# Feed-forward block: the first quantisation scale found one stage earlier, second step on x on GpSimd, second pass begun tile by tile, and unread products on TensorE between the passes

## What was changed

The tiles of the first scale move out of the feed-forward's memory, so that the maximum, its crossing, the scale, the rounding of x for the first chunk and the loading of the Silu table stand at the end of the first block. From the third chunk on GpSimd does both the rounding step and the subtraction of the magic number, two chunks ahead and between its products, and VectorE clamps in one step instead of two. GpSimd's clearing of the unused half of the last hidden tile is split: the first chunk's part first, the rest after GpSimd's first product. TensorE makes 27 products that nobody reads, 18 after the first pass, 3 and 6 around the crossing of the second maximum. In the second pass chunks 0 and 1 are rounded, clamped and multiplied tile by tile; VectorE rounds tile 0 of chunk 0 and tiles 0 and 1 of chunk 1 itself, ScalarE the rest, and GpSimd rounds two tiles of each of the chunks 3 to 7.

```diff
+                    pe.wait_ge(F["constants"], 2)
+                    pe.wait_ge(S["osum_read"], 2 * NB)
+                    pe.wait_ge(F["top_ready"], 1)
+                    nc.tensor.transpose(osum[0:1, 0, 0:P], top[:, 0:1], ident[:]).then_inc(F["top_turned"], 1)
+                    pe.wait_ge(F["top_found"], 1)
+                    mm(osum[:, 1, 0:1], row[:], lead[:, 0:1]).then_inc(F["top_spread"], 1)
...
                     schedule(act, head, tick, tail)
+
+                    act.wait_ge(F["constants"], 2)
+                    nc.scalar.activation(first[:], magic[:], ACT.Silu)
...
                     schedule(ve, head, tick, tail, chain, 2 * NK + 3 + NG * 3 + NG)

+                    ve.wait_ge(S["amax_ready"], NB)
+                    nc.vector.tensor_reduce(top[:, 0:1], amx[:], AX.X, ALU.max).then_inc(F["top_ready"], 1)
+                    ve.wait_ge(F["top_turned"], 1)
+                    nc.vector.tensor_reduce(lead[:, 0:1], osum[0:1, 0, 0:P], AX.X, ALU.max).then_inc(F["top_found"], 1)
+                    ve.wait_ge(F["top_spread"], 1)
+                    nc.vector.tensor_scalar(scl[:, 0:1], osum[:, 1, 0:1], sig[:, 0:1], 1.0 / QMAX, ALU.mult, ALU.mult
+                                            ).then_inc(F["chain"], 1)
+                    ve.wait_ge(F["chain"], 1)
+                    nc.vector.reciprocal(inv[:, 0:1], scl[:, 0:1]).then_inc(F["inverse_ready"], 1)
+                    ve.wait_ge(F["inverse_ready"], 1)
+                    ve.wait_ge(S["x2T_copied"], CH // L)
+                    nc.vector.tensor_scalar(x2t[:, :, 0:CH], x2t[:, :, 0:CH], inv[:, 0:1], MAGIC, ALU.mult, ALU.add
+                                            ).then_inc(F["x_magic"], 1)
+                    nc.vector.tensor_scalar(sga[:], sgu[:], scl[:, 0:1], None, ALU.mult).then_inc(F["scale_ready"], 1)
...
             with nc.Block() as block:
                 @block.gpsimd
                 def _(pool):
-                    nc.gpsimd.memset(magic[:], MAGIC).then_inc(F["constants"], 1)
-                    nc.gpsimd.memset(row[:], 1.0).then_inc(F["constants"], 1)
-                    pool.wait_ge(F["constants"], 2)
-                    nc.gpsimd.memset(hid[ROWS[-1]:P, NI - 1, :], 0.0).then_inc(F["constants"], 1)
-
-                    def magic_of(c):
+                    nc.gpsimd.memset(hid[ROWS[-1]:P, NI - 1, cols(0)], 0.0).then_inc(F["constants"], 1)
+
+                    def round_x(c):
                         v = x2t[:, :, cols(c)]
                         nc.gpsimd.tensor_scalar(v, v, inv[:, 0:1], MAGIC, ALU.mult, ALU.add).then_inc(F["x_magic"], 1)

+                    def whole_x(c):
+                        v = x2t[:, :, cols(c)]
+                        pool.wait_ge(F["x_magic"], c + 1)
+                        nc.gpsimd.tensor_scalar(v, v, unit[:], -MAGIC, ALU.mult, ALU.add).then_inc(F["x_whole"], 1)
+
+                    pool.wait_ge(F["x_magic"], 2)
                     pool.wait_ge(F["constants"], 3)
-                    pool.wait_ge(F["inverse_ready"], 1)
                     for c in range(NC):
-                        if 0 < c < NC - 1:
-                            magic_of(c + 1)
                         for t in range(1, NI, 2):
                             r = ROWS[t]
                             pool.wait_ge(F["ups_ready"], of(c, t))
                             nc.gpsimd.tensor_tensor(hid[0:r, t, cols(c)], ups[0:r, t // 2, :],
                                                     sil[0:r, t % 3, :], ALU.mult).then_inc(F["odd_ready"], 1)
+                            if c == 0 and t == 1:
+                                pool.wait_ge(F["odd_ready"], 1)
+                                nc.gpsimd.memset(hid[ROWS[-1]:P, NI - 1, CH:], 0.0).then_inc(F["constants"], 1)
+                                pool.wait_ge(F["constants"], 4)
+                            if c < NC - 2 and t < NI - 1:
+                                (round_x if t == 1 else whole_x)(c + 2)
+
+                    pool.wait_ge(F["inverse_ready"], 2)
+                    pool.wait_ge(F["tile_ready"], 2 * NI)
+                    stand(pool)
+                    for c in range(3, NC):
+                        v = hid[:, NI - 2:NI, cols(c)]
+                        nc.gpsimd.tensor_scalar(v, v, inv[:, 1:2], MAGIC, ALU.mult, ALU.add).then_inc(F["hid_magic"], 1)

                 @block.scalar
                 def _(act):
-                    act.wait_ge(F["constants"], 2)
-                    nc.scalar.activation(ups[:, 0, 0:1], magic[:], ACT.Silu)
                     act.wait_ge(F["inverse_ready"], 1)
-                    for c in range(2):
-                        v = x2t[:, :, cols(c)]
-                        nc.scalar.activation(v, v, ACT.Identity, bias=magic[:], scale=inv[:, 0:1]
-                                             ).then_inc(F["x_magic"], 1)
+                    v = x2t[:, :, cols(1)]
+                    nc.scalar.activation(v, v, ACT.Identity, bias=magic[:], scale=inv[:, 0:1]
+                                         ).then_inc(F["x_magic"], 1)
                     act.wait_ge(F["scale_ready"], 1)
                     for c in range(NC):
                         for t in range(NI):
@@ -2221,38 +2261,32 @@
                         last.then_inc(F["scaled"], 1)

                     act.wait_ge(F["inverse_ready"], 2)
-                    hid_magic(hid[:, 0:NI // 2, cols(0)], F["hid_halved"])
-                    hid_magic(hid[:, NI // 2:NI, cols(0)], F["hid_magic"])
-                    hid_magic(hid[:, :, cols(1)], F["hid_magic"])
+                    for t in range(1, NI):
+                        hid_magic(hid[:, t, cols(0)], F["tile_magic"])
+                    for t in range(2, NI):
+                        hid_magic(hid[:, t, cols(1)], F["tile_magic"])
+                    hid_magic(hid[:, :, cols(2)], F["rest_magic"])
                     act.wait_ge(F["scale_ready"], 2)
                     for c in range(NC):
-                        if c + 2 < NC:
-                            hid_magic(hid[:, :, cols(c + 2)], F["hid_magic"])
                         scale_down(c)
+                        if c + 3 < NC:
+                            hid_magic(hid[:, 0:NI - 2, cols(c + 3)], F["rest_magic"])

                 @block.vector
                 def _(ve):
-                    done = [0]
+                    done = [1]

                     def link(ins):
                         done[0] += 1
                         ins.then_inc(F["chain"], 1)
                         ve.wait_ge(F["chain"], done[0])

-                    def scale_of(j):
-
-                        ve.wait_ge(F["top_turned"], j + 1)
-                        nc.vector.tensor_reduce(lead[:, j:j + 1], turned, AX.X, ALU.max).then_inc(F["top_found"], 1)
-                        ve.wait_ge(F["top_spread"], j + 1)
-                        link(nc.vector.tensor_scalar(scl[:, j:j + 1], spread, sig[:, j:j + 1],
-                                                     1.0 / QMAX, ALU.mult, ALU.mult))
-                        nc.vector.reciprocal(inv[:, j:j + 1], scl[:, j:j + 1]).then_inc(F["inverse_ready"], 1)
-
-                    nc.vector.tensor_reduce(top[:, 0:1], amx[:], AX.X, ALU.max).then_inc(F["top_ready"], 1)
-                    scale_of(0)
-                    nc.vector.tensor_scalar(sga[:], sgu[:], scl[:, 0:1], None, ALU.mult).then_inc(F["scale_ready"], 1)
-
                     def quantise(c):
+                        if c >= 2:
+                            ve.wait_ge(F["x_whole"], c - 1)
+                            nc.vector.tensor_scalar(xq[:, :, cols(c)], x2t[:, :, cols(c)], -QMAX - 1.0, QMAX,
+                                                    ALU.max, ALU.min).then_inc(F["xq_ready"], 1)
+                            return
                         ve.wait_ge(F["x_magic"], c + 1)
                         nc.vector.tensor_scalar(xq[:, :, cols(c)], x2t[:, :, cols(c)], MAGIC - QMAX - 1.0, MAGIC,
                                                 ALU.max, ALU.subtract).then_inc(F["x_floor"], 1)
@@ -2263,8 +2297,8 @@
                     def largest(c, half):

                         t = half * NI // 2
-                        if c == 0:
-                            ve.wait_ge(F["constants"], 3)
+                        if c < 2:
+                            ve.wait_ge(F["constants"], 3 + c)
                         made(ve, c, t + NI // 2 - 2)
                         made(ve, c, t + NI // 2 - 1)
                         nc.vector.tensor_reduce(hmx[:, half, c:c + 1], hid[:, t:t + NI // 2, cols(c)], AX.XY, ALU.max,
@@ -2288,23 +2322,39 @@
                     largest(NC - 1, 1)
                     ve.wait_ge(F["hid_max"], 2 * NC)
                     nc.vector.tensor_reduce(top[:, 1:2], hmx[:], AX.XY, ALU.max).then_inc(F["top_ready"], 1)
-                    scale_of(1)
+                    ve.wait_ge(F["top_turned"], 2)
+                    nc.vector.tensor_reduce(lead[:, 1:2], turned, AX.X, ALU.max).then_inc(F["top_found"], 1)
```

(111 more changed lines are left out.)

## The program it belongs to

```python
def _act_fake_quant(x, clip_factor):
    scale = sigmoid(clip_factor) * jnp.max(jnp.abs(x)) / QMAX          # over all tokens
    return jnp.clip(round(x / scale), -QMAX - 1.0, QMAX) * scale

xq   = _act_fake_quant(layernorm(h), clip_x[0])                        # 4096 x 256
gate = einsum('bsh,ih->bsi', xq, _weight_fake_quant(w_gate))           # 704 hidden features
up   = einsum('bsh,ih->bsi', xq, _weight_fake_quant(w_up))
hid  = _act_fake_quant(silu(gate) * up, clip_down[0])
out  = h + einsum('bsi,hi->bsh', hid, _weight_fake_quant(w_down))
```

## Baseline

| | |
|---|---|
| time, median of 3 runs (us) | 724.21 (718.51 to 724.63) |
| profiled execution: its own time / its span (us) | 723.84 / 722.1 |
| TensorE, VectorE, ScalarE, GpSimd busy, whole span | 84%, 80%, 53%, 60% |
| 600 to 605 us: TensorE busy (us), granted clock | 1.22, 1.00 |
| 605 to 610 us: TensorE busy, granted clock | 2.02, 0.51 |
| 610 to 615 us: TensorE busy, granted clock | 1.41, 0.50 |
| 645 to 650 us: TensorE, VectorE, ScalarE, GpSimd busy | 4.50, 4.97, 4.30, 3.95 |
| 670 to 675 us: TensorE busy, granted clock | 0.37, 0.84 |
| 675 to 680 us: TensorE busy, granted clock | 0.58, 0.50 |
| 680 to 685 us: TensorE busy, granted clock | 2.76, 0.50 |
| 700 to 705 us: TensorE, VectorE, ScalarE, GpSimd busy | 4.95, 4.92, 5.00, 0.00 |

### One profiled run, no edit

How to read it: one execution, slowest core, us unless ns; L and a number is a source line. 1 busy time by engine, 2 the same in 40 slices (tenths; PEclk the granted TensorE clock), 3 DMA queues, 4 the chain that set the end, 5 groups by cost and what they waited for, 6 DMA issues and landing times. The chain is left out here.

```text
span 722.1 us, 14135 instructions
## 1 busy us (share of the span) xinstructions
PE 608.0 (84%) x4483; PEld 377.7 (52%) x4490; DVE 577.1 (80%) x1051; ACT 382.9 (53%) x729; POOL 434.6 (60%) x475
## 2 busy tenths in 40 slices
PE   4366889898989999998989899998967983898397
PEld 3244646565757566665757566665644442332143
DVE  3576587898888898989898998989849665699786
ACT  1351445454555556464555556464525445688694
POOL 5222566776677768786877868786637564576100
PEclk9666899999999999999999999999989897799699
DMA  8318255252617071635437071634254200000024
GB/s 217 94 38 196 89 118 143 34 164 44 170 37 192 15 203 47 157 112 92 150 55 190 20 198 52 152 117 88 90 86 135 43 2 0 0 1 0 1 88 146
DMA packets 95461, 68.22 MB, mean 94 GB/s; under 512 B 5056, under 2 KB 95168, under 8 KB 95424
## 3 DMA queue, kind: packets, MB, share of 16 engines
q1 hardware_dynamic: 95424, 67.75, 36.8%
HBM read 38.11 MB, written 29.36 MB: 93 GB/s over the span
## 5 line engine op out<-in xcount | busy, mean ns | idle before, releaser
L1527 DVE TENSOR_REDUCE nm<-rg 128x2 f32<-128x512 f32 x256 | 165.9, 684 | 36.6 <-PE rg L490 34.1
L1159 ACT ACTIVATE pr<-ex 128x512 f32<-128x512 f32 x256 | 138.3, 593 | 66.2 <-PE ex L490 65.0
L1938 POOL TENSOR_TENSOR pair<-pr 128x1024 f32<-128x1024 f32 x64 | 150.4, 2357 | 21.0 <-ACT pr L1159 20.9
L490 PE MATMUL rg<-kst,qst 96*128 96x256 bf16 x512 | 94.6, 282 | 9.3 <-DVE nm L1527 4.8
L490 PE MATMUL ex<-qst,kst 98*128 98x256 bf16 x512 | 80.1, 278 | 6.2 <-DMA qst<-mrow 5.8
L490 PE MATMUL osum<-pr,vs 128*32 128x256 f32 x1024 | 76.2, 391 | 1.2 <-DVE tt L1555 1.1
L490 PEld LDWEIGHTS rg<-kst,qst 96*128 96x128 bf16 x512 | 39.2, 99 | 60.6 <-DVE nm L1527 40.0
L490 PE MATMUL gen<-ewt,ekv 128*128 128x256 f32 x256 | 64.8, 400 | 1.6 <-POOL ekv L1930 1.2
L490 PEld LDWEIGHTS ex<-qst,kst 98*128 98x128 bf16 x512 | 46.4, 98 | 29.5 <-ACT pr L1159 10.2
L1567 DVE RECIPROCAL yw<-yw 128x256 f32<-128x256 f32 x32 | 56.1, 1753 | 1.1
L490 PEld LDWEIGHTS gen<-ewt,ekv 128*128 128x128 f32 x256 | 48.6, 199 | 11.1 <-DVE rest L1578 1.5
(11 more groups left out here) (144 smaller groups left out, 1269.1 us busy)
## 6 DMA issues: line engine op xcount, KB each, us to landing
split_scratch<-spl SPq DMA_DIRECT2D x32, 384.0 KB, 2.9
qst<-split_scratch SPq DMA_DIRECT2D x32, 384.0 KB, 5.9
kst<-split_scratch SPq DMA_DIRECT2D x32, 384.0 KB, 7.6
split_scratch<-spl SPq DMA_DIRECT2D x32, 256.0 KB, 3.0
xts<-in_xt SPq DMA_DIRECT2D x16, 256.0 KB, 2.9
xns<-in_xn SPq DMA_DIRECT2D x16, 256.0 KB, 3.1
split_scratch<-spl SPq DMA_DIRECT2D x32, 128.0 KB, 2.0
out_h<-x2t SPq DMA_DIRECT2D x8, 512.0 KB, 2.9
```

The source lines that it names most:

```text
L490: return nc.tensor.matmul(o, a, b, start=start, stop=stop)
L1159: nc.scalar.activation(pr[:, u % 4, 2 * half:2 * half + 2, :], ex[:, half, :], ACT.Exp, scale=float(FH) ** -0.5).then_inc(S["exp_done"], 1)
L1527: nc.vector.tensor_reduce(nm[:, b[1] % 2, j // 4 % 2, c:c + 2], rg[:, n % 2, :].rearrange("p (s k) -> p s k", s=2), AX.X, ALU.max, negate= ...
L1938: nc.gpsimd.tensor_tensor(ps2[:, m % 2], pr[:, 2 * m % 4], pr[:, 2 * m % 4 + 1], ALU.add).then_inc(S["pair_ready"], 1)
```

## A guess before measuring

The prediction took two serial gaps and a VectorE-bound first pass to set the end of the last 115 us: 724.2 - 1.6 - 2 - 0.3 - 3 = 717.3, say 717 us, range 712 to 722.5.

## Timing with the edit

Run time went up by 1.4%.

The changed kernel took 731.24 us (median of 4 runs, 729.52 to 732.74) against 722.10 us (718.51 to 724.63, 4 runs) before: a ratio of 1.0135, interval 1.010 to 1.0169: slower by 1.35%, clear of the noise.

What follows compares the result with a forecast made beforehand.

Steps and rivals of the forecast that it cites:

- First gap: From the last maximum's end (606.92) to the first product (613.61 us), before the first pass: estimated 1.6 us less.
- First pass: Six chunks lose VectorE's second clamp, GpSimd's chunk grows from 5.0 to 6.1 us: net about 2 us less.
- the clamp that fell away: First pass: VectorE's second clamp in six chunks, 0.66 us each, about 0.35 of it on the chain of waits.
- Crossing of the second maximum: Second gap, where the scale waits for the last maximum: a full clock saves about 0.3 us in its crossing.
- Second pass: After the second inverse: only the early start and moved rounding count, as VectorE and ScalarE are nearly full; 3 us less.
- the early start: Second pass: tile by tile, the 6.2 us from the inverse to the first down product become about 1.5 us.
- The way to the other side: GpSimd limits the first pass (chunk 7.2 us, clearing on path), small tiles cancel the early start: about 728 us.

## Afterwards

### Why the prediction was wrong

**The main cause.** The kernel became slower because VectorE's new one-step clamp of x was shut out by GpSimd. Twice in the first pass a clamp that takes 0.68 us beside an idle GpSimd took 5.98 and 5.49 us, each ending 0.55 us after GpSimd had run out of ready work, at 634.14 and 658.10 us. Everything that VectorE feeds stood meanwhile; TensorE was busy 0.94 of 5 us and then worked at the half clock. From the first product to the inverse of the second scale the pass took 69.83 us instead of 62.43 (62.84 from the load of the first weights, as the first product's record seems to be missing there). With one wait more on GpSimd, which made it pause for the clamp and took away no work, the same stretch took 62.13 us, and the kernel 722.16 us: 0.9962 of before (interval 0.9928 to 0.9996), where the change had made it 1.0135.

The Trainium skill's page "SBUF — State Buffer", section "Who interferes with whom", says that a VectorE instruction in a two-port mode and a GpSimd instruction exclude each other, the first to start holding the shared pair for the whole instruction. The rows agree that the two exclude each other. Read as a wait for the one instruction under way, it fits the clamps of 1.36 us with the wait on GpSimd, but not that of 5.98 us, which let four more GpSimd instructions pass.

Point by point:

1. *First gap, 1.6 us less.* Right: from the last maximum's end to the first product it was 6.69 us before and 4.94 after, or 1.35 us less counted from the load of the first weights. With the early scale alone, both passes as they were, it was 4.60 us, and the kernel took 0.9936 of before (interval 0.989 to 0.9981).

2. *First pass, about 2 us less.* Wrong, and the step that failed: it took 7.40 us more (7.00 counted from the first weight load), 9.0 to 9.4 us of the 14 us between forecast and result. The prediction added up GpSimd's work, 6.1 us in a chunk, found it below the 6.7 us that a chunk took, and took that for room. Room in the sum was not enough: what VectorE needed was a gap at the moment of its clamp, and a GpSimd that is full for nine tenths, and behind by a 3.08 us clearing, had none from 620.31 to 634.14 us. The two long clamps cost 10.1 us more than two of 0.68. The clearing had a large share, but does not make the long clamps by itself: with it moved out of the middle the pass took 65.85 us, 4.0 us less, and still had two clamps of 5.4 us; with it left there, but the subtraction of the magic number back on VectorE, the pass took 65.68 us and had no long clamp.

The gain itself was also sized too high. With GpSimd's wait, at the full clock and with no clamp over 2.56 us, the pass was 0.3 to 0.7 us shorter than before, not 2. The forecast gave 0.35 us a chunk for the clamp that fell away. A chunk took 6.57 us with the wait (636.73 to 643.30 us) against 6.74 before, 0.17 us less: the one clamp left took 1.36 us, beside a GpSimd product, where the two before took 1.07 and 0.43:

```profile
647.15 1.07 DVE L2257 TENSOR_SCALAR xq<-x2t 128x1024 bf16<-128x1024 f32 x1
648.26 0.43 DVE L2260 TENSOR_SCALAR xq<-xq 128x1024 bf16<-128x1024 bf16 x1
```

3. *Crossing of the second maximum, 0.3 us less.* The unread products kept TensorE's granted clock at 1.00 from 680 to 695 us, and the crossing, from the end of the last half chunk's maximum to the inverse, took 1.9 us instead of 2.0. Right in kind, and worth 0.1 us.

4. *Second pass, 3 us less, from the early start and the moved rounding.* It was 0.71 us less. Chunk 2's first clamp did start earlier, 9.7 us behind the inverse instead of 11.6, because it no longer waited for the first down products. The twelve tiles of chunks 0 and 1 kept VectorE until then; as whole chunks they had been clamped 8.9 us behind the inverse. Of the 1.9 us between 11.6 and 9.7, 1.4 were lost by chunk 4. There GpSimd rounded five chunks' tiles in 9.73 us without a gap, and three clamps took 2.5 us more than their own length (1.76, 2.64 and 1.75 against 0.96, 1.75 and 0.96). With GpSimd held until VectorE adds the residual, the second pass took 43.3 us, 2.8 less than before: the term was sound by this trace, and the same shutting out ate it.

5. *The way to the other side.* The prediction named it, with about 728 us, and gave slower by over 1% a chance of 0.07: GpSimd as the limit, stretched by waits against VectorE. The place was right, the direction of the wait was not. GpSimd's instructions kept their lengths (1.33 us a product, 1.12 us a step); VectorE waited. Two signs of it stood in the profile of before. There a clamp of this size took from 0.68 to 1.75 us, the longest beside a GpSimd product. And the forecast itself had named a VectorE operation that stretched under GpSimd's 3.51 us clearing, ending 0.04 us after it (at 612.16 us), which took 0.23 us once that clearing was short:

```profile
610.39 1.77 DVE L2253 TENSOR_SCALAR sga<-sgu,scl 128x12 f32<-128x12 f32 x1
```

**What stays open.** The first block ended 4.0 us later in the profiled execution, 610.88 against 606.92 us. Four later executions of the same first block ended it at 606.44, 611.11, 616.00 and 619.18 us, and two larger sets of runs of the kernel before had medians of 725.66 us (31 runs) and 724.69 us (13 runs), so I take it for spread; then the change itself costs the other 4.9 us of the profile, about 0.7%. No run here settles how much of the measured 1.35% is this spread.

With GpSimd's wait in the first pass and one like it in the second, and all of the change kept, the kernel took 718.32 us, 0.9919 of before (interval 0.9876 to 0.9962). That the clamp stands behind GpSimd is shown; which part of the chip makes it stand was not measured.

### What to carry to other kernels

When work is moved from VectorE to GpSimd, ask not only whether the sum of GpSimd's work fits in the time of a chunk, but whether it leaves a gap where VectorE's next scale-and-clamp of SBUF data falls; here a GpSimd that ran ahead without a wait held it up for up to 5.98 us, until it ran out of ready work. A wait that places GpSimd's work beside VectorE's reductions or its reads of PSUM can be faster than none. In a profile such a stop looks like work: an engine "busy" with one instruction of several times its usual length, while all others idle.

### What the runs showed of the hardware that was not expected

A VectorE clamp of 128x1024 float32 took 0.68 us beside an idle GpSimd, 1.36 us when one GpSimd product was under way and GpSimd then waited for it, and up to 5.98 us when GpSimd went on without a wait. VectorE's maxima (128x1536, 1.74 us) and its products from PSUM (0.74 us) kept their lengths beside the same GpSimd work. Not every GpSimd instruction that follows at once keeps the clamp out: with the second step back on VectorE, the clamp at 639.20 us got in between GpSimd's product and its rounding, which then took 1.56 us instead of 1.12. There GpSimd had been idle for 1.05 us just before the product. VectorE's second clamp got in behind that rounding too, and GpSimd's next product took 1.43 us instead of 1.27. What decides who goes next was not tried.
